# Graph attention layer on one core: the widest tile of the third group moved out of the ring, and the adjacency cast in 13 steps instead of 14

**Profiler page.** How to read it: one execution, slowest core, us unless ns; L and a number is a source line. 1 busy time by engine, 2 the same in 40 slices (tenths; PEclk the granted TensorE clock), 3 DMA queues, 4 the chain that set the end, 5 groups by cost and what they waited for, 6 DMA issues and landing times.

```text
span 667.6 us, 8453 instructions
## 1 busy us (share of the span) xinstructions
PE 513.3 (77%) x2354; PEld 390.6 (59%) x2354; DVE 480.8 (72%) x1150; ACT 319.8 (48%) x673; POOL 362.8 (54%) x389
## 2 busy tenths in 40 slices
PE   2899999806554379885969688999999776899990
PEld 1556655504332267663757567777787565787880
DVE  7565547639798978999849998999765979851112
ACT  1433443415664345764683431565655542646541
POOL 6412212157724558563774188788888888531123
PEclk9999999867856688897997888999999987999995
DMA  7999999999999656876882045445552354300001
GB/s 245 374 402 415 411 411 414 399 402 340 413 410 386 247 169 237 303 279 216 332 238 73 7 129 161 139 132 156 179 163 83 89 157 123 103 17 17 17 18 48
DMA packets 49136, 147.78 MB, mean 221 GB/s; under 512 B 13054, under 2 KB 24076, under 8 KB 40896
## 3 DMA queue, kind: packets, MB, share of 16 engines
q0 software_dynamic: 23792, 71.94, 32.1%
q1 hardware_dynamic: 25296, 75.26, 29.8%
HBM read 141.32 MB, written 20.97 MB: 243 GB/s over the span
## 4 chain that ended last, share of the span: by engine, by line
DVE 46%; PE 23%; DMA 10%; issue 9%; POOL 7%; ACT 3%; SPq 1%; POOLq 1%; DVEq 0%; ACTq 0%
DMA adj_i_sb<-in_adj 7%; DVE score L958 7%; DVE ring L957 7%; DVE ring L977 6%; PE bank L1258 5%; PE bank L1244 5%; DVE ring L981 4%; POOL ring L544 4%; PE bank L1135 3%; PE bank L1153 3%; PE bank L1183 2%; DVE words_left L802 2%; DMA ring<-rec_scratch,rec 1%; DVE words L806 1%; PE bank L1137 1%
## 5 line engine op out<-in xcount | busy, mean ns | idle before, releaser
L544 POOL DMA_INDIRECT ring<-rec_scratch,rec x172 | 207.2, 1205 | 52.2 <-issue 51.9
L604 ACT ACTIVATE adj_b_sb<-adj_i_sb 128x2048 bf16<-128x2048 int32 x64 | 121.9, 1906 | 94.2 <-DMA adj_i_sb<-in_adj 90.3
L1244 PE MATMUL bank<-h1T,w_sb 128*128 128x256 f32 x512 | 126.8, 401 | 13.8 <-ACT uT L678 13.8
L1258 PE MATMUL bank<-w_sb,uT 128*128 128x256 f32 x512 | 120.1, 389 | 3.5 <-ACT uT L678 3.4
L1244 PEld LDWEIGHTS bank<-h1T,w_sb 128*128 128x128 f32 x512 | 101.5, 203 | 32.0 <-issue 17.4
L1258 PEld LDWEIGHTS bank<-w_sb,uT 128*128 128x128 f32 x512 | 97.3, 195 | 18.8 <-ACT uT L678 6.1
L1153 PE MATMUL bank<-adj_b_sb,bit_diag 128*128 128x256 bf16 x512 | 78.7, 317 | 26.9 <-DVE adj_b_sb L793 21.6
L678 ACT ACTIVATE uT<-bank,cols 128x256 f32<-128x256 f32 x128 | 58.3, 474 | 73.4 <-PE bank L1244 73.3
L540 POOL DMA_INDIRECT ring<-rec_scratch,rec x32 | 50.2, 1568 | 66.3 <-issue 50.4
L1153 PEld LDWEIGHTS bank<-adj_b_sb,bit_diag 128*128 128x128 bf16 x512 | 56.9, 113 | 45.1 <-issue 23.9
L1135 PE MATMUL bank<-early,ring 128*128 128x512 f32 x128 | 63.8, 623 | 15.7 <-DMA early<-in_bv 11.7
(11 more groups left out here) (145 smaller groups left out, 706.6 us busy)
## 6 DMA issues: line engine op xcount, KB each, us to landing
adj_i_sb<-in_adj SPq DMA_DIRECT2D x64, 1024.0 KB, 9.4
rec_scratch<-y_sb POOLq DMA_DIRECT2D x12, 384.0 KB, 7.0
ring<-in_xT SPq DMA_DIRECT2D x32, 128.0 KB, 11.7
rec_scratch<-uT POOLq DMA_DIRECT2D x10, 384.0 KB, 8.1
rec_scratch<-ring POOLq DMA_DIRECT2D x10, 384.0 KB, 7.3
ring<-rec_scratch,rec POOLq DMA_INDIRECT x204, 5.0
rec_scratch<-in_x POOLq DMA_DIRECT2D x8, 384.0 KB, 9.3
w_sb<-in_w1T SPq DMA_DIRECT2D x1, 1024.0 KB, 12.1
```

The lines of the kernel that those rows point to most:

```text
L544: pool.indirect_dma_start(ring[:, u + 2 + i, :], None, kv_rows, bass.IndirectOffsetOnAxis(rec[:, s, i:i + 1], 0), bounds_check=2 * N - 1, ...
L604: nc.scalar.activation(adj_b_sb[:, i % BB, :], adj_i_sb[:, i % AB, :], ACT.Square, accum_out=row_sum[:, t, half:half + 1]).then_inc(adj_ca ...
L1244: ins = nc.tensor.matmul(ff1_ps_at(u, f), w1_sb[:, k, f * P:(f + 1) * P], h1T[:, k, :], start=k == 0, stop=k == KD - 1)
L1258: nc.tensor.matmul(ff2_bank(u, i)[:, 0:D], uT[:, f, i * P:(i + 1) * P], w2_sb[:, f, :], start=f == 0, stop=False)
```

**Starting point.**

- median of 3 runs: 668.24 us (666.99 to 669.42)
- the profiled execution: time, span: 669.35 us, 667.6 us
- mean granted clock of TensorE: 0.887 of full speed
- PE busy: 513.3 us (77%)
- DVE busy: 480.8 us (72%)
- POOL busy: 362.8 us (54%)
- ACT busy: 319.8 us (48%)

**Reference program.**

```python
mask = adj.astype(jnp.float32) + jnp.eye(n, dtype=jnp.float32)
q, k, v = ...                                    # h @ W.T + b, 8 heads of 32
scores = jnp.einsum('nhd,mhd->hnm', q, k) / jnp.sqrt(jnp.float32(D_K))
scores = jnp.where(mask[None, :, :] == 0, jnp.float32(-1000000000.0), scores)
attn = jax.nn.softmax(scores, axis=-1)
ctx = jnp.einsum('hnm,mhd->nhd', attn, v).reshape(n, D_MODEL)
h1 = _layer_norm(h + ctx @ Wo.T + bo, ln1_g, ln1_b)
ff = jax.nn.relu(h1 @ W1.T + b1) @ W2.T + b2
return _layer_norm(h1 + ff, ln2_g, ln2_b)
```

**Modification.** Tile 27, the third group's widest (16 slots, 17 fetches), no longer lies in the ring. It has a place of its own over the buffers of the adjacency, which are free once the third group is sorted, and a semaphore of its own. Its fetches are given two to a step from step 16 on, at the head of the step's table, on top of the limit of 8 and 5. The last 28 of the adjacency's casts are spread in threes, so that the third group's lists, and with them its sort, are one step earlier.

```diff
-    LISTED = (0, 7, 17)
+    LISTED = (0, 7, 16)
...
+    WIDE = FIRST[-1] + ORDER[-1].index(0)
...
+        at = 0 if n == WIDE or end + cap[n] + 2 > RU else end
...
+        ring_after.append(-1 if n == WIDE else max(held, default=-1))
...
-    for n in range(T):
+    for n in (n for n in range(T) if n != WIDE):
         for i in range(-1, cap[n]):
             last = max(last, n - 4, min(n - 2, ring_after[n] + 1), LISTED[group_of[n]])
             while 4 <= last < n - 2 and len(fetches.get(last, ())) >= (ODD_STEP if last % 2 else EVEN_STEP):
                 last += 1
             fetches.setdefault(last, []).append((n, i))
+
+    for i in range(-1, cap[WIDE]):
+        step = LISTED[-1] + (i + 1) // 2
+        at = sum(m == WIDE for m, _ in fetches.setdefault(step, []))
+        fetches[step].insert(at, (WIDE, i))
...
-    CASTS = (3, 3, 4, 3, 3, 3, 2, 3, 3, 2, 3, 3, 3, 2)
+    CASTS = (3, 3, 4, 3, 3, 3, 3, 3, 3, 3, 3, 3, 3)
...
-        adj_i_sb = sb("adj_i_sb", [P, AB, HALF], i32)
-        adj_b_sb = sb("adj_b_sb", [P, BB, HALF], bf16)
+        adj_area = sb("adj_area", [P, AB * HALF + BB * HALF // 2])
...
+        wide = adj_area[:, 0:(cap[WIDE] + 2) * 2 * D].rearrange("p (u n) -> p u n", n=2 * D)
...
+        wide_in = sem("wide_in")
...
+        def room(n):
+
+            return wide if n == WIDE else ring[:, ring_at[n]:ring_at[n] + cap[n] + 2, :]
+
+        def fetched(n):
+            return (wide_in, 16 * (cap[n] + 1)) if n == WIDE else (rows_in[n % GB], gathers[n])
...
-                    wait(pool, ctx_ready, max(ring_after[n], n - GB) + 1)
-                    wait(pool, x_kept, max(ring_after[n], n - GB) + 1)
+                    if n != WIDE:
+                        free = max(ring_after[n], n - GB)
+                        wait(pool, ctx_ready, free + 1)
+                        wait(pool, x_kept, free + 1)
```

More of the change, by code:

```diff
@@ L57, in graph_attention_kernel @@
     cap = [SLOTS[g][s] for g in range(NG) for s in ORDER[g]]
-    LISTED = (0, 7, 17)
+    LISTED = (0, 7, 16)
     RU = 42
     GB = 6
+    WIDE = FIRST[-1] + ORDER[-1].index(0)
     ring_at, ring_after, gathers, gather_step = [], [], [], []
+    end = 0
     for n in range(T):
-        at = ring_at[-1] + cap[n - 1] + 2 if n else 0
-        if at + cap[n] + 2 > RU:
-            at = 0
+        at = 0 if n == WIDE or end + cap[n] + 2 > RU else end
         ring_at.append(at)
-        held = [m for m in range(n) if ring_at[m] < at + cap[n] + 2 and at < ring_at[m] + cap[m] + 2]
-        ring_after.append(max(held, default=-1))
-        gathers.append((gathers[n - GB] if n >= GB else 0) + 16 * (cap[n] + 1))
+        held = [m for m in range(n) if m != WIDE and ring_at[m] < at + cap[n] + 2 and at < ring_at[m] + cap[m] + 2]
+        ring_after.append(-1 if n == WIDE else max(held, default=-1))
+        gathers.append((gathers[n - GB] if n >= GB and n - GB != WIDE else gathers[n - 2 * GB] if n >= 2 * GB else 0)
+                       + 16 * (cap[n] + 1))
+        if n != WIDE:
+            end = at + cap[n] + 2
         free = ring_after[n] + 1
@@ L181, in graph_attention_kernel @@
         neg_half = sb("neg_half", [P, 2 * UNIT])
-        adj_i_sb = sb("adj_i_sb", [P, AB, HALF], i32)
-        adj_b_sb = sb("adj_b_sb", [P, BB, HALF], bf16)
+        adj_area = sb("adj_area", [P, AB * HALF + BB * HALF // 2])
+        adj_i_sb = adj_area[:, 0:AB * HALF].bitcast(i32).rearrange("p (b n) -> p b n", b=AB)
+        adj_b_sb = adj_area[:, AB * HALF:].bitcast(bf16).rearrange("p (b n) -> p b n", b=BB)
+        wide = adj_area[:, 0:(cap[WIDE] + 2) * 2 * D].rearrange("p (u n) -> p u n", n=2 * D)
         diag_i = sb("diag_i", [P, T], i32)
@@ L534, in fetch @@
             def fetch(n, i):
-                s, u = sorted_at[n], ring_at[n]
+                s, to, signal = sorted_at[n], room(n), fetched(n)[0]
                 if i < 0:
                     pool.wait_ge(rec_made, group_of[n] + 1)
-                    wait(pool, ctx_ready, max(ring_after[n], n - GB) + 1)
-                    wait(pool, x_kept, max(ring_after[n], n - GB) + 1)
-                    pool.indirect_dma_start(ring[:, u:u + 2, :].rearrange("p u n -> p (u n)"), None, rec_dram,
+                    if n != WIDE:
+                        free = max(ring_after[n], n - GB)
+                        wait(pool, ctx_ready, free + 1)
+                        wait(pool, x_kept, free + 1)
+                    pool.indirect_dma_start(to[:, 0:2, :].rearrange("p u n -> p (u n)"), None, rec_dram,
                                             bass.IndirectOffsetOnAxis(rec[:, s, S:S + 1], 0),
-                                            bounds_check=N - 1, oob_is_err=False).then_inc(rows_in[n % GB], 16)
+                                            bounds_check=N - 1, oob_is_err=False).then_inc(signal, 16)
                 else:
-                    pool.indirect_dma_start(ring[:, u + 2 + i, :], None, kv_rows,
+                    pool.indirect_dma_start(to[:, 2 + i, :], None, kv_rows,
                                             bass.IndirectOffsetOnAxis(rec[:, s, i:i + 1], 0),
-                                            bounds_check=2 * N - 1, oob_is_err=False).then_inc(rows_in[n % GB], 16)
+                                            bounds_check=2 * N - 1, oob_is_err=False).then_inc(signal, 16)
             def inverse_root(w):
@@ L610, in keep_x @@
             def keep_x(n):
-                act.wait_ge(rows_in[n % GB], gathers[n])
+                act.wait_ge(*fetched(n))
                 wait(act, squared[0], n - 3)
-                nc.scalar.activation(x_res[:, n % 4, :], ring[:, ring_at[n], 0:D], ACT.Copy).then_inc(x_kept, 1)
+                nc.scalar.activation(x_res[:, n % 4, :], room(n)[:, 0, 0:D], ACT.Copy).then_inc(x_kept, 1)
             def weigh(n):
@@ L952, in score_rows @@
             def score_rows(n):
[L954 to L957, removed]
+                s, c = sorted_at[n], cap[n]
+                keys = room(n)[:, 1:c + 2, 0:D]
+                dve.wait_ge(*fetched(n))
+                link(nc.vector.tensor_tensor(keys, keys, room(n)[:, 0, D:2 * D].unsqueeze(1).to_broadcast([P, c + 1, D]), ALU.mult))
                 link(nc.vector.tensor_reduce(score[:, 0:c + 1, :], keys.rearrange("p c (h d) -> p c h d", h=H), AX.X, ALU.add))
@@ L968, in sum_values @@
             def sum_values(n):
-                u, c = ring_at[n], cap[n]
+                c = cap[n]
                 w = weight[n % 2][:, 0:c + 1, :]
-                values = ring[:, u + 1:u + c + 2, D:2 * D]
+                values = room(n)[:, 1:c + 2, D:2 * D]
                 by_head = values.rearrange("p c (h d) -> p c h d", h=H)
```

**Effect.** The kernel now needs 2.2% more time.

| | before | after |
|---|---|---|
| median | 668.58 us (4 runs, 666.99 to 669.42) | 682.40 us (4 runs, 680.60 to 683.19) |
| ratio after / before | | 1.0217, 95% interval 1.0194 to 1.0239 |
| span of the profiled execution | 667.6 us | 680.2 us |
| PE, DVE, ACT, POOL busy | 513.3, 480.8, 319.8, 362.8 us | 520.0, 480.5, 318.9, 368.4 us |
| mean granted clock of TensorE | 0.887 | 0.881 |

The account below looks back on a forecast made before the run. POOL was taken to set the pace in steps 16 to 30. Step 30 near 580 instead of 569.90 us, an unchanged tail and nothing for the earlier sort gave about +9.5 us: 677.5 us, range 667 to 683 us.

Parts of the forecast that it names:

- POOL and not the ring sets the pace: Steps 16 to 30: POOL waits for nothing, at 1.30 us per fetch, so lifting the ring's limit only reorders fetches.
- The root of step 23: On POOL, behind 14 more fetches (18.2 us), it moves from 488.65 to about 507 us; DVE starts step 24 near 507.8.
- Steps 26, 28 and 30: DVE's later steps: root for step 26 about 525 us, step 28 near 551, step 30 near 580 instead of 569.90.
- the earlier sort saves DVE about 2 us of waiting where POOL is behind anyway, which is worth nothing: Third group's sort, one step earlier: about 2 us less DVE waiting, counted as no gain because POOL is behind there.
- The feed forward tail keeps its length: The feed forward tail on PE behind step 30 was claimed to keep its length.
- The sum: Whole kernel: about +9.5 us, with nothing for the earlier sort, giving 677.5 us.
- The other side, 663 us: Steps 16 to 30: cheaper early fetches, last waits gone, nothing lost ahead, ending near 663 us; chance 0.15 for faster.
- Step 30's 1.52 us: One of the last waits, 3.66 and 1.52 us, that the other side claimed would go with steps 27 and 28 emptier.

**Why the prediction was right in its main mechanism and too low in its size.**

The main cause of the outcome is the order of POOL's work. POOL issues the fetches one after the other at about 1.30 us each and waits for almost nothing from about step 16 to step 28; DVE waits for what POOL does in between, above all for the reciprocal root of the variances, which POOL makes in odd steps and DVE needs in the next even one. The change keeps the number of fetches, issues 14 more of them ahead of the root of step 23, and 9 more ahead of those of steps 25 and 27. With everything of the change kept but the old order put back, the kernel took 670.35 us (ratio 1.0037) instead of 682.40 us (1.0217): 12.0 us of the 14.5 us (2.17% of 668 us) are the order's.

- **POOL and not the ring sets the pace.** Right. The ring's limit was lifted and the fetches it had held back brought nothing; issuing tiles 28 to 31 early, with the wide tile at its old steps, alone gave the whole loss (683.31 us).
- **The root of step 23 moves by 14 fetches, 18.2 us, to 507 us, and step 24 starts at 507.8 us.** Right, 1 us short: 507.85 and 508.93 us. With the old order put back alone the root came at 489.11 us, 0.5 us later than before the change. So the order made 18.7 us of the 19.2 us, 1.34 us for each of the 14 fetches.
- **Steps 26, 28 and 30 start near 525, 551 and 580 us.** Right within 1.7 us: 526.67, 552.64 and 580.99 us. What holds step 28 is POOL's root of step 27, with nine more fetches ahead of it; with tiles 28 to 31 at their old steps and the wide tile still spread, DVE waited for no root there, and the kernel took 676.51 us. So the wide tile's spreading costs about 6 us by itself, and the early tiles 28 to 31 about 12 us by themselves: the two delays overlap and do not add up.
- **The step that failed: "the earlier sort saves DVE about 2 us of waiting where POOL is behind anyway, which is worth nothing".** It costs. The list of casts changed alone took 670.28 us, ratio 1.0031 (1.0013 to 1.0049), 2.1 us. The 2.14 us that DVE had waited for PE at the end of the sort did go; but the sort's work now comes before the wide sum of tile 14, whose last step starts 6.5 us later (401.64 against 395.17 us), and POOL, the bottleneck, stands 1.55 us waiting to reuse that tile's place. That this pause makes the 2.1 us is read from the traces; no run shows it alone.
- **"The feed forward tail keeps its length".** This step failed too, by 0.9 us: from step 30 to the last layer norm it is 84.27 us against 83.37 us before (83.36 us with the old order put back). In the trace DVE waits 1.51 us for ACT's weights at 602 us, where it had waited 0.48 us; why ACT comes later there was not tested.
- **The sum.** It came out too small in every term. The order was worked out as 10.1 us at step 30 and given as 9.5 us; against the kernel with the old order put back, the traces show 10.6 us at step 30 (580.99 against 570.37 us) and, with the longer tail, 11.5 us at the last layer norm, and the timed runs 12.0 us. All the rest of the change was put at nothing; the timed runs have 2.5 us for it, 2.1 us with the casts alone. Together that is 14.5 us by the ratio and 13.8 us by the medians, 4.9 us above the 677.5 us forecast and at the range's upper end. The traces show only 12.0 us of it at the last layer norm (12.7 us between the two profiled executions), so some 2 us of the timed loss stand in no row.
- **The other side, 663 us, on which the fetches moved ahead come cheaper, the emptier steps 27 and 28 end the last waits, and nothing is lost ahead.** Step 30's 1.52 us did go. POOL's issues of indirect DMAs were shorter on average (1.30 us against 1.38 us between 440 and 570 us), but the 14 moved fetches still put the root off by 18.7 us, and 26.4 us of waits in steps 20 to 24, where there had been 6.5 us, outweigh all of it.

What was not foreseen is that the root isn't the only work behind the fetches. With it taken off POOL's queue in both kernels (a plain reciprocal on DVE instead, the root left out) they took 674.15 and 664.34 us, still 9.8 us apart: late rows of tile 20, for which DVE waits 4.92 us, and scatters that free ACT's output buffers too late (waits of 3.25 and 3.91 us) take its place. In that pair the lag grows from 0.7 us at step 20 to 12.3 us at step 26, where the two orders of fetches differ; the old order was not put back alone in it. So the loss goes with the order on POOL, and which of its results DVE misses first can change.

**What to carry to other kernels.**

When an in-order engine has no idle time, loading ahead is not free: whatever is issued early goes in front of something another engine needs sooner. Count the issues ahead of each result that is waited for, with the old and the new order, and multiply by one issue; here that, with DVE's own work between the steps, gave the starts of steps 24 to 30 to within 1.7 us. Room made in a buffer is worth something only if a wait for that buffer stands in the trace, and work moved ahead on a second engine has to be checked for what the bottleneck takes from behind it.

**What the runs showed of the hardware.**

A single issue of an indirect DMA took 5.17 us instead of 1.00 us while DVE ran an elementwise product of two operands in SBUF; the two issues that began while DVE ran a reduction of the same input took 1.00 us each. The timelines of DVE and of POOL in the kernel after:

```profile
535.23 4.69 DVE L978 TENSOR_TENSOR adj_area<-adj_area 128x4352 f32<-128x4352 f32 x1
539.95 4.68 DVE L979 TENSOR_REDUCE score<-adj_area 128x136 f32<-128x4352 f32 x1
```

```profile
535.62 5.17 POOL L565 DMA_INDIRECT ring<-rec_scratch,rec  x1 [0.31 <-issue]
541.10 1.00 POOL L565 DMA_INDIRECT ring<-rec_scratch,rec  x1 [0.30 <-ACT early L634]
542.40 1.00 POOL L565 DMA_INDIRECT ring<-rec_scratch,rec  x1 [0.30 <-issue]
```

The Trainium skill, page "SBUF — State Buffer", section "Who interferes with whom", says that a DVE instruction with two SBUF inputs contends with a GpSimd instruction that reads SBUF, and that `tensor_reduce` never contends on trn2. The trace agrees with the second (1.00 us); it agrees with the first (5.17 us) if the issue counts as an instruction that reads SBUF, as the index column it is given lies there, which was not tested. The same section reports that a probe showed `tensor_tensor` not stalling DMA, and infers that it leaves descriptor generation the interface it needs; for these indirect DMAs the trace differs (5.17 us against 1.00 us), and the measurement decides.
